# Moving late loads, table reads and ring loads in the expert stage of an fp32 adaLN attention and mixture-of-experts kernel

### Which function is being tuned?

```python
h = x @ down_w + down_b                       # 512 -> 256
logits = x @ router_w + router_b - COST_LAMBDA * cost
topv, topi = top_k(softmax(logits), 2)
gate = softmax(topv)
for k in range(2):                            # 8 experts, hidden 256, 512, 768, 1024, 256, ...
    mask = one_hot(topi[..., k], 8)
    acc = sum(gelu(gelu(h * mask[..., e:e+1]) @ w1[e] + b1[e]) @ w2[e] + b2[e] for e in range(8))
    out += acc * gate[..., k:k+1]
out += 0.1 * (gelu(gelu(h) @ shared_w1 + shared_b1) @ shared_w2 + shared_b2)
out = out @ up_w + up_b + gelu(x) @ core_w + core_b
```

### What was edited?

Four things are done. The loads of the late activations (two quarters, each of two 512 KB transfers) leave SyncE's queue, where they stood ahead of expert 5's x tiles, and go to GpSimd behind the last weights. ScalarE and VectorE read one entry of the tile table before each expert, where they read three at a time in the front; TensorE's reads stay. The eight small operations that sort the gates by row go from VectorE's front to VectorE (two) and GpSimd (six). GpSimd's ring loads, block 5 on, wait for the end of expert 0 (`a_expert` 1) where they waited for the first x tile.

```diff
 # SyncE
                     if e == E - 3:
                         sp.dma_start(corr_rhs[E:2 * E, :], a["e_b2"]).then_inc(d_corr, 16)
                         sp.dma_start(corr_rhs[2 * E:KX, :], a["s_b2"].unsqueeze(0)).then_inc(d_corr, 16)
-                        sp.wait_ge(e_h, FRONT * HB)
-                        for q in range(2, NB // QB):
-                            load_gh(sp, ght_buf[q % 2], q)
 # GpSimd
+                def gates_by_row():
...
+                    for k in range(2):
+                        step(pool.tensor_tensor(is_lower[:, 2, :], gate[:, 0, :], is_lower[:, k, :], ALU.mult))
+                        step(pool.tensor_tensor(is_lower[:, 3, :], gate[:, 1, :], is_lower[:, 1 - k, :], ALU.mult))
+                        step(pool.tensor_tensor(gate_by_row[:, k, :], is_lower[:, 2, :], is_lower[:, 3, :], ALU.add))
...
                 pool.wait_ge(e_y, Y0)
-                pool.wait_ge(d_xs, 16)
+                gates_by_row()
+                pool.wait_ge(a_expert, 1)
                 load_in_turn(EARLY - 1, RING)
...
                 pool.dma_start(w_up_t[:].bitcast(F32), ...).then_inc(d_up, 16)
+                for q in range(2, NB // QB):
+                    for s in range(2):
+                        pool.dma_start(ght_buf[q % 2][:, s, :]..., ght_dram[:, q * QB:(q + 1) * QB, s, :]).then_inc(d_gh_again, 16)
+                    pool.wait_ge(d_gh_again, 32 * (q - 1))
 # ScalarE
-                    if u >= 2:
-                        first_tiles(act, first, min(E, (u - 1) * 3))
...
+                first_tiles(act, first, 1)
...
                 for e in range(E):
                     nb = NBK[e]
+                    first_tiles(act, first, e + 1)
                     with act.Fori(first[e], first[e + 1]) as T:
 # VectorE
-                    if u >= 2:
-                        first_tiles(dve, first, (u - 1) * 3)
...
-                    if u == 2:
-                        gates_by_row()
-                first_tiles(dve, first, E)
+                first_tiles(dve, first, 1)
...
                 for e in range(E):
                     nb = NBK[e]
+                    first_tiles(dve, first, e + 1)
...
 # TensorE
-                        pe.wait_ge(d_gh[q % 2], 32 * (q // 2 + 1))
+                        if u < FRONT:
+                            pe.wait_ge(d_gh[q % 2], 32)
+                        else:
+                            pe.wait_ge(d_gh_again, 32 * (q - 1))
```

More of the change, by code:

```diff
@@ L1101, in adaln_moe_program @@
             gate_by_row = sb("gate_by_row", [P, 2, NT])
+            is_lower = sb("is_lower", [P, 4, NT])
             zz = sb("zz", [P, 4, NT])
@@ L1118, in adaln_moe_program @@
             d_lower, d_ws_again, s_lower, s_stored = [sem(f"d_lower{g}") for g in range(NT // YL)], sem("d_ws_again"), sem("s_lower"), sem("s_stored")
+            d_gh_again, p_by_row = sem("d_gh_again"), Sem(sem("p_by_row"))
             d_got = [sem(f"d_got{r}") for r in range(YR)]
@@ L1162, in rows @@
                 return dram[bass.ds(first, ST), :].rearrange("(t p) d -> p t d", p=P)
-            P_ZERO, P_CONST = 1, 3
+            P_ZERO, P_CONST, P_BY_ROW = 1, 3, 6
             def load_blocks(eng, k0, k1):
@@ L1222, in _, with step @@
                 scatter(pool, NB - 1)
+                def gates_by_row():
+                    def step(ins):
+                        pool.wait_ge(p_by_row.sem, p_by_row.inc(ins))
+                    pool.wait_ge(v_gates, 1)
+                    pool.wait_ge(v_idx, 1)
+                    for k in range(2):
+                        step(pool.tensor_tensor(is_lower[:, 2, :], gate[:, 0, :], is_lower[:, k, :], ALU.mult))
+                        step(pool.tensor_tensor(is_lower[:, 3, :], gate[:, 1, :], is_lower[:, 1 - k, :], ALU.mult))
+                        step(pool.tensor_tensor(gate_by_row[:, k, :], is_lower[:, 2, :], is_lower[:, 3, :], ALU.add))
+                    assert p_by_row.count == P_BY_ROW
                 def load_in_turn(k0, k1):
@@ L1238, in _ @@
                 pool.dma_start(w_up_t[:].bitcast(F32), split_dram[:, NHALF - LC:NHALF, :, :]).then_inc(d_up, 16)
+                for q in range(2, NB // QB):
+                    for s in range(2):
+                        pool.dma_start(ght_buf[q % 2][:, s, :].rearrange("p (b n) -> p b n", b=QB).bitcast(F32),
+                                       ght_dram[:, q * QB:(q + 1) * QB, s, :]).then_inc(d_gh_again, 16)
+                    pool.wait_ge(d_gh_again, 32 * (q - 1))
                 pool.wait_ge(a_expert, expert_of(SHARED_AGAIN) + 1)
@@ L1387, in route @@
                     v0, v1 = y_rows[:, 0, :], y_rows[:, 1, :]
+                    vk.inc(dve.tensor_tensor(is_lower[:, 0, :], v0, v1, ALU.is_lt))
+                    vk.inc(dve.tensor_tensor(is_lower[:, 1, :], v1, v0, ALU.is_lt))
                     vk.inc(dve.tensor_tensor(by_row[:, 0, :], v0, v1, ALU.min))
@@ L1390, in route @@
                     dve.tensor_copy(y_idx[:], by_row).then_inc(v_idx, 1)
[L1392 to L1400, removed]
                 def add_lower(i):
@@ L1433, in _ @@
                         dve.tensor_tensor(xT[1][:], x_bank[:], xT[0][:].bitcast(F32), ALU.subtract).then_inc(v_xlo, 1)
+                dve.wait_ge(p_by_row.sem, P_BY_ROW)
                 for j in range(NB - FRONT):
```

### Where does the old version spend its time?

How to read it: one execution, slowest core, us unless ns; L and a number is a source line. 1 busy time by engine, 2 the same in 40 slices (tenths; PEclk the granted TensorE clock), 3 DMA queues, 4 the chain that set the end, 5 groups by cost and what they waited for, 6 DMA issues and landing times. The chain is left out here.

```text
span 843.7 us, 14940 instructions
## 1 busy us (share of the span) xinstructions
PE 757.8 (90%) x5393; PEld 685.6 (81%) x5393; DVE 559.5 (66%) x1318; ACT 409.2 (48%) x739; POOL 168.0 (20%) x166
## 2 busy tenths in 40 slices
PE   7569999999899999999999999886689679999998
PEld 7448898888888888888889888786579679999965
DVE  3777757858866886885886885746545335554686
ACT  3574565465455466457447546444244234444411
POOL 0313102132132221211302303012001000070350
PEclk9989999999989999999999999999999879999999
DMA  7449203313322332331341331804487875141143
GB/s 264 168 148 359 82 1 138 113 64 109 105 88 76 113 125 75 114 114 49 113 150 51 113 125 51 349 13 142 160 286 233 279 249 175 50 134 65 44 146 123
DMA packets 51183, 113.01 MB, mean 134 GB/s; under 512 B 5522, under 2 KB 25387, under 8 KB 48179
## 3 DMA queue, kind: packets, MB, share of 16 engines
q1 hardware_dynamic: 39890, 80.48, 27.0%
q0 software_dynamic: 5520, 26.22, 9.3%
q10 hardware_dynamic: 5712, 5.51, 1.9%
HBM read 62.37 MB, written 49.82 MB: 133 GB/s over the span
## 5 line engine op out<-in xcount | busy, mean ns | idle before, releaser
L950 PE MATMUL ps_pv<-v_rows,att 128*128 128x96 f32 x1024 | 136.2, 278 | 9.3 <-ACT att L536 8.9
L950 PEld LDWEIGHTS ps_pv<-v_rows,att 128*128 128x128 f32 x1024 | 128.3, 196 | 13.1 <-ACT att L536 7.6
L717 DVE TENSOR_REDUCE rowmax<-ps_s 128x2 f32<-128x512 f32 x128 | 87.9, 688 | 35.2 <-PE ps_s L905 35.0
L536 ACT ACTIVATE att<-ps_a 128x512 f32<-128x512 f32 x128 | 75.4, 593 | 57.4 <-PE ps_a L930 57.2
L838 PE MATMUL ps_mm<-early,xt_or_ght 128*128 128x512 f32 x180 | 82.4, 458 | 16.9 <-DVE xt_or_ght L651 12.6
L454 POOL TENSOR_TENSOR sq<-qkraw 128x512 f32<-128x512 f32 x32 | 35.1, 1096 | 270.6 <-ACT qkraw L514 270.5
L1326 DVE CAST hid_hi<-hid_f 128x256 fp32r<-128x256 f32 x118 | 34.9, 296 | 73.7 <-ACT hid_f L1254 68.6
L169 POOL DMA_INDIRECT slots_scratch<-gh_tok,slot_idx x32 | 42.0, 1313 | 151.6 <-DVE slot_idx L161 144.3
L840 PE MATMUL ps_mm<-early,xt_or_ght 128*128 128x512 f32 x180 | 72.1, 401 | 0.0
L839 PE MATMUL ps_mm<-early,xt_or_ght 128*128 128x512 f32 x180 | 72.0, 400 | 0.0
L930 PE MATMUL ps_a<-stacks 100*128 100x256 f32 x256 | 58.3, 309 | 1.8 <-DVE stacks L778 1.1
(11 more groups left out here) (321 smaller groups left out, 2003.8 us busy)
## 6 DMA issues: line engine op xcount, KB each, us to landing
split_scratch<-half_split SPq DMA_DIRECT2D x44, 512.0 KB, 2.9
half_src<-in_e_w SPq DMA_DIRECT2D x40, 256.0 KB, 3.3
ring_late<-split_scratch POOLq DMA_DIRECT2D x9, 1024.0 KB, 5.2
early<-split_scratch POOLq DMA_DIRECT2D x7, 1024.0 KB, 5.7
y_scratch<-gh_tok SPq DMA_DIRECT2D x1, 6400.0 KB
early<-split_scratch SPq DMA_DIRECT2D x6, 1024.0 KB, 13.3
gh_tok<-slots_scratch SPq DMA_DIRECT2D x21, 256.0 KB, 2.8
y_scratch<-y_slots ACTq DMA_DIRECT2D x21, 256.0 KB, 2.6
```

Of the source, the lines that this page charges most:

```text
L536: act.activation(att[:, h % 4, :], b_a[h % 2][:], ACT.Exp).then_inc(a_exp, 1)
L717: dve.tensor_reduce(rowmax[:, (h // HG) % 2, :, h % HG], b_s[h % 2][:].rearrange("p (t k) -> p t k", t=TB), AX.X, ALU.max).then_inc(v_max, 1)
L950: mm = pe.matmul(b_pv[:, o:o + PVW], att[:, h % 4, k * SEQ + t * P:k * SEQ + (t + 1) * P], v_rows[:, k, h * VW:h * VW + PVW], start=k == 0 ...
```

### What were the times without the change?

| what | us |
|---|---|
| median of 3 runs | 849.94 (847.17 to 855.81) |
| the profiled execution | 845.66, span 843.7 |
| TensorE busy in the span | 757.8 (90%) |
| VectorE busy | 559.5 (66%) |
| ScalarE busy | 409.2 (48%) |
| GpSimd busy | 168.0 (20%) |

### What was predicted before the run?

TensorE was taken to be bound by its inputs: x tiles, tables and hidden halves. 18 us off and 5.5 on made 12.5 us less than 849.94, so 837 us, range 829 to 844.

### What happened to the run time?

Change in run time: -0.68%.

The kernel after the change took 840.84 us (median of 20 runs, 835.58 to 851.61) beside 847.33 us (841.17 to 856.50) before: ratio 0.9932, 95% interval 0.9906 to 0.9959, so 5.8 us less (0.68% of 847.33), between 3.5 and 8.0. The ratio leaves out the runs over 1.5% above the fastest of their kernel, so it is not the quotient of the two medians. The profiled execution took 837.8 us with a span of 836.0; TensorE is busy 761.7 us (91%), VectorE 559.2, ScalarE 408.8, GpSimd 169.7. The forecast was 837 us.

The account below looks back on a forecast made before the run.

Parts of the forecast that it names:

- front: table reads and gates: Before expert 0: VectorE drops six table reads and the gates, TensorE still reads its own table; 1.5 us off.
- experts 0 to 3: ring loads held: Expert 0: x waits under ring loads go, 3 us off; experts 2 and 3: new stall of about 3.5 us.
- table reads at each expert: Start of each later expert: ScalarE table read of about 0.6 us, TensorE feels 0.4; 2 us on.
- the wait before expert 5: Before expert 5: x waits behind late-activation loads; moving them takes off 11.5 us, and 2 us for the clock.

### Why the direction was right and the gain half of what was forecast

The forecast was 12.5 us less, 837 us in a range of 829 to 844. The time is 840.84 us, inside the range, but the gain by the ratio is 5.8 us, 0.68%: the forecast gave 0.80 to more than 1% and 0.16 to what came. That 837 lies so near owes something to luck. It was counted down from 849.94 us, the median of three runs, where 20 runs gave 847.33; from there the same sum gives 834.8 us.

Whole times scatter more than the gain, so the parts are read inside the profiles. The stage starts with TensorE's rank matmul, behind the attention, and each expert ends with a mark, a small write of ScalarE. The forecast's terms beside the two traces, before and after (minus is quicker):

| part | forecast, us | traces, us |
|---|---|---|
| front: table reads and gates | -1.5 | -4.2 |
| experts 0 to 3: ring loads held | +0.5 | +4.0 |
| experts 4 and 5: late loads moved | -13.5 | -10.3 |
| table reads at each expert (traces: experts 6 and 7) | +2 | +0.8 |
| behind expert 7 | 0 | +2.1 |
| sum | -12.5 | -7.8 |

Two terms make the gain fall short between the traces: the wait before expert 5 gave back 3.2 us less than forecast, and the held ring loads cost 3.5 us more. The front made up 2.7 us of it.

**What made the kernel faster.** The move of the late loads off the sync queue is the main cause. Measured to the mark of expert 7 it is worth 6.9 us alone (207.18 to 200.29), 8.7 us when it is taken out of the finished change (206.01 to 197.34), and 5.0 us between the two kernels that have the table reads and early ring loads (203.32 to 198.31). Before, TensorE sat idle 11.77 us ahead of expert 5, until an x tile landed that had been issued behind 2 MB of other loads; after, its waits for x in that place are 1.08 and 1.75 us. Experts 4 and 5 together took 43.7 to 46.8 us in the four kernels with the loads on the sync queue and 36.5 to 40.4 in the three with them moved behind the last weights. The timed ratio of the whole change is 0.9932 (0.9906 to 0.9959). With the late loads put back it is 0.9984 (0.9936 to 1.0033), so by times alone the two are not told apart; the traces carry this point, one per kernel.

**The step that was mis-sized: the wait before expert 5.** The forecast took 13.5 us off for it, the 11.77 us of one trace almost whole and 2 us for the lower clock behind it. It was worth 5.0 to 8.7 us. First, that trace was a bad case: in three other kernels with the loads in the same place the wait was 4.96, 7.87 and 7.88 us; why it differs so much is not shown. The 10.3 us between the two traces start from that case. Second, the x tiles of experts 4 and 5 still come under a 1 MB ring load, so that waits of 1.1 to 1.8 us stay or come up beside it. When the same loads were issued at about the same moment on GpSimd's queue, the wait was 5.35 us: the place in the queue and the bytes in flight both count, in shares that this one run does not settle.

**The front: mechanism right, size too small.** The forecast gave 1.5 us to the shorter work of VectorE, as TensorE's own table reads, three at a time, would stay in the way. The first expert matmul came 4.2 us earlier (21.53 us after the start of the stage for 25.77), and 4.1 with the table reads and gates alone. Before, VectorE stood still at its two groups of three reads for 2.28 and 1.89 us, 4.2 us together:

```profile
597.88 0.30 DVE L1326 CAST hid_hi<-hid_f 128x256 fp32r<-128x256 f32 x1 [2.28 <-issue]
...
602.37 0.29 DVE L1326 CAST hid_hi<-hid_f 128x256 fp32r<-128x256 f32 x1 [1.89 <-issue]
```

Of TensorE's own reads only the first group shows after the change, 0.71 us (1.97 before); at the later ones its matmuls follow each other without a wait. That these would hold it up is the step that failed.

```profile
596.57 1.70 PE L1483 MATMUL ps_t<-ght_late,early 128*128 128x256 f32 x12 [0.71 <-issue]
```

**Ring loads: right in kind, the loss too small.** The forecast took 3 us off in expert 0 and put 3.5 us on before experts 2 and 3. Held alone, they gave 2.8 us in expert 0 and took 6.1 in expert 3: the wait for a block is 4 to 5.2 us, and the granted clock is 0.60 in the 4 us behind it after the change, which the forecast left out. (TensorE runs 1.2 to 1.3 us ahead of the mark of expert 2 and not 2, a small error.) What it missed as well is that a shorter front with early ring loads makes expert 0 longer, 18.9 to 19.0 us for 17.0, since x then lands later under the first blocks (waits of up to 2.8 us, and in one of the two traces a stretch at half the clock); so held loads are worth 4.7 us there, once the front is short. Over experts 0 to 3, where the hold acts, it cost 4.0 us in the old kernel, 1.5 in the changed one and 1.8 with the table reads and gates alone. To the end of expert 7, where the varying waits of experts 4 and 5 come in, holding them moved the time by +1.1, -1.0 and +2.7 us. By the times, the changed kernel with the ring loads early again has a ratio of 0.9866 (0.9784 to 0.9948) to the kernel before, not told apart from 0.9932 with them held. Whether the hold helps in the median run is open.

**Table reads at each expert: right.** Forecast at 0.4 us each for TensorE; experts 6 and 7 took 0.75 us more together (79.88 to 80.63), and 0.7 to 0.8 in all kernels that have them.

**What the sum did not hold.** The stage ended 9.8 us earlier at the mark of expert 7, and the rest of the kernel, which the change leaves alone, took 55.45 us for 53.39. The granted clock was 0.63 from 796 to 800 us there, 1.00 in the trace before. Kernels without the table reads showed 53.3, 55.4 and 57.1 us, those with them 54.0 to 55.5, so no one part of the change is seen to own it. From 9.8 less 2.1 there remain 7.7 us in the traces, inside the 3.5 to 8.0 us of the times.

### What carries over to other kernels?

A wait that one trace shows at the end of a chain of transfers is not what its removal returns: ask what else is in flight beside it and will stay, and take off only the part that goes. Look at it in more than one trace, too: here the same order of loads gave 4.96 to 11.77 us. A load that is put off to relieve one stage has to be set against the first stage that needs its last block, with the clock that TensorE has behind the new wait; here 2.8 to 4.8 us gained in expert 0 cost 6.0 to 6.5 in expert 3. And where the stage ahead scatters by more than the gain, compare marks inside the profile, not only whole times.

### What did the runs show of the hardware that was not expected?

- The same attention code ended between 579.74 and 591.21 us in eight profiles, with a mean granted clock over the first 580 us of 0.96 to 0.98: a scatter of 11 us, more than any part of the change. The two that ended last, at 591 us, had the lowest clock, 0.96.
- After the change, the granted clock was 0.63 over 796 to 800 us although TensorE was busy all 4 us of it and 3.54 of the 4 us ahead, and 0.60 over 648 to 652 us behind a wait of 4.83 us.
- A 256 KB x tile was used 4.7 us after its issue beside 1 MB ring loads, 8.7 us with 2 MB more in flight on another queue, and 9.1 to 13.0 us behind 2 MB on its own in four kernels; the shortest landing in the profile after was 2.5 us.
